# A fused token-mixing, attention and quantised feed-forward layer: parts of V and Q moved within a step, the setup reordered on all engines

## The diff under test

In a step of TensorE, Q's chunks 0 and 1 stay at the end, Q's chunks 2 and 3 go near the start of the following step, V's chunk 0 goes behind the head sums and its other chunks behind the second product; the transposes of xn move ahead of the head sums. VectorE, ScalarE and GpSimd get a new order in a step too. In the setup W2 is issued by ScalarE's queue, W2's evacuation stands behind the second norm of tile 0, the tables are built in other portions, and GpSimd takes deviations ahead of row coefficients. The single count of finished projections becomes one each for K, Q and V; the diff shows the core, without these waits.

```diff
@@ -121,7 +120,7 @@
...
-        LATE = (PAIRS - 4 * TP)
+        LATE = (PAIRS - 6 * TP)
...
@@ -132,7 +131,8 @@
...
-        prep = early2[:, 2304:4096].rearrange("p (a n) -> p a n", a=2)
+        prep = early2[:, 2304:4096 - P].rearrange("p (a n) -> p a n", a=2)
+        ones = early2[:, 4096 - P:4096]
...
@@ -289,8 +289,6 @@
                          w1.rearrange("(f p) d -> p f d", p=P)).then_inc(w1_in, 16)
             sp.dma_start(wqkv_sb[:, :, :], w_qkv.rearrange("(k p) n -> p k n", p=P)).then_inc(wqkv_in, 16)
             sp.dma_start(wout_sb[:, :, :], w_out.rearrange("(k p) n -> p k n", p=P)).then_inc(wout_in, 16)
-            sp.dma_start(w2_raw.rearrange("p (d f) -> p d f", d=DC),
-                         w2.rearrange("(d p) f -> p d f", p=P)).then_inc(w2_in, 16)
 
             sp.dma_start(tokens[N_ROWS:SEQ, :, :].rearrange("t c l -> c t l"), txt[:, :, :]).then_inc(txt_in, 16)
 
@@ -425,57 +423,73 @@
+            def numerator(t):
+
+                pool.wait_ge(qs_ready, t + 1)
+                pool.wait_ge(scanned, 2 * t + 2)
+                nc.gpsimd.tensor_tensor(by_seg(eqk[:, 0, :]), by_seg(eqk[:, 0, :]), scan_out[0], MULT).then_inc(num_ready, 1)
+
+            def deviation1(t):
+                rstd_of(t, mean1[:, 1:2], mv1, ve1, ve1_ready, rstd1, rstd1_ready)
+                shift_of(t, mean1[:, 0:1], rstd1, rstd1_ready, shift1, shift1_ready)
+
+            def deviation2(t):
+                rstd_of(t, mean2[:, 1:2], mv2, ve2, ve2_ready, rstd2, rstd2_ready)
+                shift_of(t, mean2[:, 0:1], rstd2, rstd2_ready, shift2, shift2_ready)
+
             def step(s, half, rows):
                 more = rows and (not is_static(s) or s < ROW_TILES - POOL_LEAD)
-                first = is_static(s) and s == -1
+                if has(s, 2):
+                    deviation1(s + 2)
+                if is_static(s) and s == 0:
+                    coefs(4, 0, 0)
+                    coefs(4, 0, 1)
                 if has(s, 0):
 
                     pool.wait_ge(xc_ready, s + 1)
                     if is_static(s):
                         pool.wait_ge(b2_in, 16)
                     nc.gpsimd.tensor_tensor(h1[:, half, :], h1[:, half, :], b2_bc, ADD).then_inc(h1b_ready, 1)
-                if more and not first:
+                if more:
+                    if is_static(s) and s == 1:
+                        pool.wait_ge(tables_ready, 2)
                     powers(s + POOL_LEAD, 1 - half, 0)
-                if has(s, 2) and (not is_static(s) or s > -2):
-                    rstd_of(s + 2, mean1[:, 1:2], mv1, ve1, ve1_ready, rstd1, rstd1_ready)
-                    shift_of(s + 2, mean1[:, 0:1], rstd1, rstd1_ready, shift1, shift1_ready)
-                if has(s, 1):
-
-                    pool.wait_ge(qs_ready, s + 2)
-                    pool.wait_ge(scanned, 2 * (s + 1) + 2)
-                    nc.gpsimd.tensor_tensor(by_seg(eqk[:, 0, :]), by_seg(eqk[:, 0, :]), scan_out[0], MULT).then_inc(num_ready, 1)
-                if more and not first:
+                if has(s, 1):
+                    numerator(s + 1)
+                if more:
                     powers(s + POOL_LEAD, 1 - half, 1)
                 if has(s, 0):
                     rstd(s, ve3, ve3_ready, rstd3, rstd3_ready)
                 if has(s, 1):
-                    rstd_of(s + 1, mean2[:, 1:2], mv2, ve2, ve2_ready, rstd2, rstd2_ready)
-                    shift_of(s + 1, mean2[:, 0:1], rstd2, rstd2_ready, shift2, shift2_ready)
-                if first:
-                    pool.wait_ge(tables_ready, 1)
-                    for r in range(2):
-                        powers(s + POOL_LEAD, 1 - half, r)
+                    deviation2(s + 1)
                 if more:
                     coefs(s + POOL_LEAD, 1 - half, 0)
                     coefs(s + POOL_LEAD, 1 - half, 1)
 
 
             pool.wait_ge(first_operands, 1)
-            for r in range(2):
-                powers(1, 1, r)
+            powers(1, 1, 0)
+            powers(1, 1, 1)
+            deviation1(0)
             pool.wait_ge(coef_ready, 1)
             coefs(1, 1, 0)
-            rstd_of(0, mean1[:, 1:2], mv1, ve1, ve1_ready, rstd1, rstd1_ready)
-            shift_of(0, mean1[:, 0:1], rstd1, rstd1_ready, shift1, shift1_ready)
             coefs(1, 1, 1)
             pool.wait_ge(second_tables, 1)
-            for r in range(2):
-                powers(2, 0, r)
+            powers(2, 0, 0)
+            powers(2, 0, 1)
             pool.wait_ge(w_abs_done, 8)
-            for r in range(2):
-                coefs(2, 0, r)
-            step(-2, 0, True)
-            step(-1, 1, True)
+            coefs(2, 0, 0)
+            deviation1(1)
+            numerator(0)
+            coefs(2, 0, 1)
+            powers(3, 1, 0)
+            deviation2(0)
+            powers(3, 1, 1)
+            coefs(3, 1, 0)
+            coefs(3, 1, 1)
+            pool.wait_ge(tables_ready, 1)
+            powers(4, 0, 0)
+            powers(4, 0, 1)
             all_steps(pool, step)
 
 
@@ -527,7 +541,8 @@
 
             def xT_out(t):
                 act.wait_ge(xn_T, t + 1)
-                wait_reuse(act, qkv_done, 3 * t)
+                wait_reuse(act, v_done, t)
+                wait_reuse(act, q_done, t)
                 nc.scalar.activation(xT[:, :, :], ps_t[:, :].rearrange("p (a n) -> p a n", a=DC),
                                      ACT.Copy).then_inc(xT_ready, 1)
 
@@ -600,82 +615,89 @@
 
                 if has(s, -1):
                     z3_out(s - 1, 0)
+                if has(s, 1):
+                    exps(s + 1, (1,))
+                if has(s, -1):
+                    z3_out(s - 1, 1)
+                if has(s, 2):
+                    norm1_apply(s + 2, half)
                 if has(s, 0):
                     z1_out(s)
-                if has(s, -1):
-                    z3_out(s - 1, 1)
                 if rows:
                     rows_out(s + K_LEAD)
-                if has(s, 0):
-                    gelu(s, 0)
-                if has(s, 2):
-                    norm1_apply(s + 2, half)
-                if has(s, 1) and has(s, 2):
-                    carry(s + 1)
-                if has(s, 1):
-                    den_out(s + 1)
                 if has(s, 2):
                     xT_out(s + 2)
                 if has(s, 0):
+                    gelu(s, 0)
+                if has(s, 1) and has(s, 2):
+                    carry(s + 1)
+                if has(s, 0):
                     gelu(s, 1)
+                if has(s, 1):
+                    den_out(s + 1)
+                if has(s, 0):
                     square3_of(s)
+                    z3_in(s)
                 if has(s, 2):
                     exps(s + 2, (0,))
                 if has(s, 1):
                     norm2_apply(s + 1, 1 - half)
-                if has(s, 0):
-                    z3_in(s)
-                if has(s, 2):
-                    exps(s + 2, (1,))
+
+            def spread_vector(dst, src, n, arrived):
+                act.dma_start(dst, src.rearrange("(a n) -> a n", a=1).to_broadcast([P, n])).then_inc(arrived, 16)
 
             act.wait_ge(planes_T, 2)
             nc.scalar.activation(g_T, ps_v[:, 0:2 * P].rearrange("p (a n) -> p a n", a=2), ACT.Copy
                                  ).then_inc(g_T_ready, 1)
             for j in range(4):
                 w_sum(0, j)
+            act.wait_ge(wqkv_in, 16)
+            act.dma_start(w2_raw.rearrange("p (d f) -> p d f", d=DC),
+                          w2.rearrange("(d p) f -> p d f", p=P)).then_inc(w2_in, 16)
             for j in range(3):
                 w_rescale(0, j)
             rows_out(0)
             w_rescale(0, 3)
+            norm1_apply(0, 0)
+            w_evacuate(0, 0)
+            xT_out(0)
+            w_evacuate(0, 1)
             w_sum(1, 0)
-            w_evacuate(0, 0)
-            w_evacuate(0, 1)
             w_sum(1, 1)
+            exps(0, (0,))
             w_evacuate(0, 2)
             w_evacuate(0, 3)
-            norm1_apply(0, 0)
-            xT_out(0)
             w_sum(1, 2)
+            exps(0, (1,))
             w_sum(1, 3)
-            w_evacuate(0, 4)
-            w_evacuate(0, 5)
-            exps(0, (0,))
-            w_evacuate(0, 6)
-            w_evacuate(0, 7)
-            exps(0, (1,))
             rows_out(1)
-            w_rescale(1, 0)
-            nc.scalar.activation(late_squares, squares[:, :, :, 4 * TP:PAIRS], ACT.Copy).then_inc(squares_out, 1)
+            for n in range(4, 8):
+                w_evacuate(0, n)
             nc.scalar.activation(ident_half, ident[:, :], ACT.Copy).then_inc(ident_ready, 1)
-
             carry(0)
             den_out(0)
             norm1_apply(1, 1)
             xT_out(1)
-            for j in range(1, 4):
+            nc.scalar.activation(late_squares, squares[:, :, :, 6 * TP:PAIRS], ACT.Copy).then_inc(squares_out, 1)
+            for j in range(3):
                 w_rescale(1, j)
+            norm2_apply(0, 0)
```

(168 more changed lines are left out.)

## The program it belongs to

```python
V = jnp.exp(dA_log[:, :, None] * l)
K = 2.0 * jnp.einsum('chn,hnl->chl', Ct, V).real            # token rows, (8, 256, 512)
h = jnp.concatenate([K, txt], axis=1)                        # (8, 333, 512)

def attn(x):                                                 # 16 heads of 32
    q, k, v = split(x @ w_qkv)
    q, k = elu(q) + 1, elu(k) + 1
    running_kv, running_ksum = decay_scan(k * v), decay_scan(k)
    den = clip(sum(q * running_ksum, per head), 1e-6, None)
    return (q * running_kv / den) @ w_out

def bitlinear(x, w, b):                                      # w to -1, 0, 1 by mean(|w|); x to int8 by max of its row
    return einsum('bsd,fd->bsf', activation_quant(x), weight_quant(w)) + b

def ffn(x):
    y = gelu(bitlinear(x, w1, b1))                           # 512 -> 2048
    return bitlinear(layernorm(y, gamma, beta), w2, b2)      # 2048 -> 512

h = h + attn(layernorm(h))
h = h + ffn(layernorm(h))
```

## Baseline

| | |
|---|---|
| time, median of 3 runs (range) | 749.22 us (748.1 to 749.41) |
| profiled execution, its time and its span | 748.35 us, 746.6 us |
| TensorE busy, share of the span | 593.7 us, 80% |
| VectorE busy | 539.1 us, 72% |
| ScalarE busy | 410.6 us, 55% |
| GpSimd busy | 339.8 us, 46% |
| TensorE busy from 20 to 50, 80 to 110, 146 to 200 us | 6.8, 12.4, 38.4 us |
| TensorE busy from 200 to 400, 600 to 700 us | 186.7, 93.7 us |

### Its profile

How to read it: one execution, slowest core, us unless ns; L and a number is a source line. 1 busy time by engine, 2 the same in 40 slices (tenths; PEclk the granted TensorE clock), 3 DMA queues, 4 the chain that set the end, 5 groups by cost and what they waited for, 6 DMA issues and landing times.

```text
span 746.6 us, 12898 instructions
## 1 busy us (share of the span) xinstructions
PE 593.7 (80%) x4800; PEld 442.3 (59%) x4800; DVE 539.1 (72%) x791; ACT 410.6 (55%) x521; POOL 339.8 (46%) x381
## 2 busy tenths in 40 slices
PE   2148278049999899898999999999999999999553
PEld 2038257028568577585685775877786777677221
DVE  5995332928888797786887967877877887787742
ACT  1576247025566655665556556657666665766342
POOL 0088920395685765855857758521211221121100
PEclk9558679659999999999999999999999999999876
DMA  6950103200101111011011110011010001000000
GB/s 231 411 201 2 29 15 151 62 0 16 39 20 29 29 29 28 15 27 36 20 28 28 28 28 17 28 44 30 15 29 21 11 27 28 14 14 16 15 14 11
DMA packets 29538, 34.28 MB, mean 46 GB/s; under 512 B 18004, under 2 KB 19412, under 8 KB 28604
## 3 DMA queue, kind: packets, MB, share of 16 engines
q1 hardware_dynamic: 28924, 30.37, 13.5%
q10 hardware_dynamic: 576, 3.41, 1.2%
HBM read 24.07 MB, written 10.96 MB: 47 GB/s over the span
## 4 chain that ended last, share of the span: by engine, by line
PE 35%; DVE 24%; issue 13%; ACT 5%; POOL 1%; DVEq 0%; ACTq 0%; POOLq 0%
PE bank L1179 9%; PE bank_pair L1152 7%; PE bank L1138 7%; DVE arena L922 6%; PE bank_qk L1124 6%; DVE small L926 6%; PE bank_qk L1162 2%; DVE attn_work L860 2%; DVE small L882 2%; ACT arena L579 1%; DVE attn_work L854 1%; PE bank L1021 1%; ACT xT L531 1%; ACT arena L565 1%; DVE attn_work L846 1%
## 5 line engine op out<-in xcount | busy, mean ns | idle before, releaser
L1124 PEld LDWEIGHTS bank_qk<-xT,wqkv_sb 128*128 128x128 f32 x1344 | 157.2, 194 | 19.5 <-issue 10.2
L1124 PE MATMUL bank_qk<-xT,wqkv_sb 128*128 128x128 f32 x1344 | 161.5, 279 | 5.4 <-ACT xT L531 5.3
L904 DVE SCALAR_TENSOR_TENSOR arena<-bank_pair,small,arena 128x1024 f32<-128x1024 f32 x42 | 53.8, 1281 | 68.0 <-PE bank_pair L1152 68.0
L1138 PE MATMUL bank<-w2T,arena 128*128 128x512 bf16 x336 | 88.6, 400 | 7.0 <-ACT arena L565 7.0
L426 POOL TENSOR_TENSOR small<-small 128x1 f32<-128x1 f32 x63 | 35.0, 555 | 125.8 <-DVE small L917 122.5
L1152 PE MATMUL bank_pair<-w1T,arena 128*128 128x512 bf16 x336 | 90.0, 416 | 1.5 <-ACT arena L572 0.8
L597 ACT ACTIVATE arena<-arena 128x1024 f32<-128x1024 f32 x42 | 44.2, 1053 | 74.6 <-DVE arena L904 74.6
L1179 PE MATMUL bank<-wout_sb,arena 128*128 128x512 f32 x168 | 78.1, 609 | 2.2 <-DVE arena L874 2.2
L1124 PE MATMUL bank<-xT,wqkv_sb 128*128 128x128 f32 x672 | 78.6, 275 | 0.0
L1124 PEld LDWEIGHTS bank<-xT,wqkv_sb 128*128 128x128 f32 x672 | 76.7, 192 | 0.1
L387 POOL TENSOR_TENSOR kprod<-tab 128x512 f32 (+1 forms) x30 | 43.4, 1445 | 70.8 <-DVE tab L766 35.4
(11 more groups left out here) (159 smaller groups left out, 1109.0 us busy)
## 6 DMA issues: line engine op xcount, KB each, us to landing
arena<-in_L_ffn_w_dram SPq DMA_DIRECT2D x2, 4096.0 KB, 22.0
h_sb<-token_rows SPq DMA_DIRECT2D x21, 256.0 KB
out_dram<-arena SPq DMA_DIRECT2D x20, 256.0 KB
token_rows<-kst SPq DMA_DIRECT2D x16, 256.0 KB, 2.6
wqkv_sb<-in_L_attn_w_qkv_dram SPq DMA_DIRECT2D x1, 3072.0 KB, 24.7
token_rows<-in_txt_dram SPq DMA_DIRECT2D x1, 1232.0 KB
w1T<-in_x_dram SPq DMA_DIRECT2D x1, 1024.0 KB, 5.5
wout_sb<-in_L_attn_w_out_dram SPq DMA_DIRECT2D x1, 1024.0 KB, 19.1
```

The source lines that it names most:

```text
L904: V.scalar_tensor_tensor(g_ff[:, part], pair[:, :], r1, b1_bc[:, part], MULT, ADD).then_inc(gpre_ready, 1)
L1124: ins = nc.tensor.matmul(bank[:, f * P:(f + 1) * P], wqkv_sb[:, k, w0 + f * P:w0 + (f + 1) * P], xT[:, k, :], start=(k == 0), stop=(k == D ...
L1138: ins = nc.tensor.matmul(ps_o[:, :], yqT[:, f, :], w2T[:, f, :], start=(f == 0), stop=(f == FC - 1))
```

## Expected

TensorE was taken to bound the steady steps, with nothing net gained there; the setup gives 5 + 19 + 10 = 34 us, the end costs 2, so 749 - 32 = 717, taken as 716 us, range 695 to 734.

## On the chip

Slower: a run takes 13.0% more time than it did.

The kernel takes 846.04 us after the change (median of 4 runs, 844.39 to 848.34), against 748.79 us before on the same chip: a ratio of 1.130, 95% interval 1.127 to 1.133. It is 97 us slower, where 33 us less was forecast.

The account below looks back on a forecast made before the run.

Parts of the forecast that it names:

- I expect these to cancel: Steady steps: TensorE's 1.3 to 2 us back a step offsets deviation and application exposed ahead of scale1, over some 20 steps.
- TensorE bounds the steady steps: Steady steps: TensorE is the limit, waiting 1.65 us for the query sum and 0.33 us for xT; late step 0.93 us.
- The waits that V and Q were meant to fill: TensorE's steps: Q's last chunks at the start and V's in the middle cover its waits, giving 1.3 to 2 us each.
- The setup was forecast to give 34 us: Setup: deviation of tile 1 earlier 5 us, second norm of tile 0 and tables 19, deviation of tile 2 10.
- TensorE's three waits of 17.67, 19.32 and 10.19 us: TensorE in the setup: 47.2 us together, of which about 5, 19 and 10 us were expected to go.
- Two small terms: Last tile pays about 2 us more; W2 on ScalarE's queue arrives as before.
- The forecast's strongest way to the other side: Steps: exposed deviation and V's blocks lengthen each of 20 by 2.2 us, 44 together, to 760 us; slower given 0.06.

## Looking back

### Why the prediction failed

The main cause: the new orders of the steps make VectorE stand 11.6 us in a step with token rows, where it stood 6.1 us before and 3.6 us with the same setup, GpSimd's new order and the old step orders on the other three engines. VectorE's own work is about the same in all of them (22.6, 24.0 and 23.0 us), so the step grows from 26.6 to 34.1 us. With the new setup and GpSimd's new order but TensorE, VectorE and ScalarE in their old step orders the kernel took 705.34 us; with the new step orders it took 846.04 us. They cost 141 us. VectorE's longest waits in one step, in the kernel before, then with the new setup and GpSimd's new order alone:

```profile
313.70 1.28 DVE L904 SCALAR_TENSOR_TENSOR arena<-bank_pair,small,arena 128x1024 f32<-128x1024 f32 x1 [3.79 <-PE bank_pair L1152]
...
321.18 0.69 DVE L878 TENSOR_TENSOR arena<-h_sb,bank 128x512 f32<-128x512 f32 x1 [1.84 <-PE bank L1179]
```

```profile
309.90 1.28 DVE L927 SCALAR_TENSOR_TENSOR arena<-bank_pair,small,arena 128x1024 f32<-128x1024 f32 x1 [1.82 <-PE bank_pair L1177]
```

**"I expect these to cancel" was the step that failed.** The forecast set 1.3 to 2 us a step given back by TensorE against an exposed deviation of the second norm of about the same size, and so counted nothing net in the steps. The 18 steps between the head sums of tile 2 and of the last tile took 105.8 us more than before, 5.9 us each. VectorE's timeline names the waits, against the kernel with the old step orders and the new setup: 3.84 us for the second norm's application, new; 7.7 us instead of 2.3 us for the two halves of the first product; about 1.3 us less for the division and the output product. Together they are 8 us more of waiting. The deviation was only one station of a loop:

- The second norm stands behind the third norm's scaling, and ScalarE applies it behind the third norm's scaling (2.38 us), a table load (1.28 us), K's exponential and its Relu (1.0 us).
- The first norm of the next tile comes later by that, and its application (which gives xn) stands ahead of z1's copy on ScalarE. That copy brings the first product's transposed input out of PSUM, so the first product of another tile waits for the norm.
- Xn's transposes, the head sums and a chunk of V stand between the halves of the first product and wait for the same xn.

Moving z1's copy ahead on ScalarE alone brought 846 to 817 us. Moving the second norm's application ahead alone brought nothing (845 us), but with z1's copy moved too it brought 817 to 793 us. Putting the first product's halves close together brought 768 us. A link off the longest way shows no gain until that way is shortened. These three links are 78 of the 141 us. The other 63 us were not divided further by runs, and their cause stays open. In the kernel at 768 us VectorE still stood 2.2 us for the second norm, 0.8 us for K's exponentials, 1.0 us for the third norm's rstd and 1.9 us for the second product, none of which stands in a step of the kernel at 705 us beyond 0.5 us. The second norm's place in VectorE's order was not moved back alone.

**"TensorE bounds the steady steps" held for the old orders and not for the new ones.** From 300 to 420 us TensorE was busy 112.3 of 120 us before (94%; the 80% of the page is over the whole span, with the setup), 118.8 us with the new setup and GpSimd's new order, and 95.2 us with the new step orders, where it stands 5.98 us in a step for ScalarE. Each engine runs its order once per step and the engines wait for each other in a ring, so a new order makes a new longest way round that ring, and the bound read from the old one says nothing of it. VectorE's round before was 24.0 us of work and 6.1 us of waits, 5.6 us of them for products of TensorE.

**The waits that V and Q were meant to fill needed no filling, and were worth more than their length.** With the new setup and GpSimd's new order alone the head sums followed without a wait and the projection waited 0.25 us, with V and Q where they were. Before, the head sums waited 1.65 us, and they and the three blocks of products behind them, up to xn's transposes, took 6.03 us, at a granted clock of 0.67 in the first 5.17 us; without the wait they took 4.33 us at 1.00. The 1.65 us and these 1.70 us are nearly all of the 3.44 us by which the step fell, from 30.08 to 26.64 us; the forecast had put 1.3 to 2 us on these waits. The first product's second half in TensorE's timeline, before and then without the wait:

```profile
310.91 2.67 PE L1152 MATMUL bank_pair<-w1T,arena 128*128 128x512 bf16 x8
```

```profile
307.97 1.89 PE L1177 MATMUL bank_pair<-w1T,arena 128*128 128x512 bf16 x8
```

**The place of V was not free either.** With the old step orders and V alone moved ahead of the spread, the kernel took 784.12 us instead of 705.34 us. V's 3.84 us of matmuls became a wait of 4.24 us of VectorE's division. The split of Q alone cost 3.4 us (708.79 us).

**The setup was forecast to give 34 us and gave 19.** The new setup with all step orders as before, GpSimd's too from step 1 on, took 730.14 us. The stations did move: in the change tile 1's deviation came 9.2 us earlier (5 were counted) and the second norm of tile 0 15.5 us earlier (19 were counted). But the stations were summed as though each gain reached the end. Of TensorE's three waits of 17.67, 19.32 and 10.19 us the first and the third were gone in the kernel at 730.14 us; the second, counted as 19 us, still lasted 13.10 us, and new waits of 7.48 and 3.95 us for VectorE's division stood ahead of two output products. At tile 1's head sums 9.4 us had arrived, at tile 2's 14.8 us. In the change itself only 7.4 us were left there, because the new order of step 0 put a new wait into it: TensorE stood 17.77 us for z1's copy, queued behind the application of the first norm of tile 2, whose sums VectorE took only behind the tables, which it built until 133.2 us.

**GpSimd's order in the steps was given no price, and was worth 25 us.** With it the kernel went from 730.14 to 705.34 us. In its old order its products of powers ran beside VectorE's scans and query sum; a pair of scans took 4.12 us and the query sum 1.48 us, with the new order 3.10 and 0.66 us. With the old order the head sums waited 1.67 us for that sum in a step with token rows, with the new one not at all. The forecast took durations from the rows as fixed.

**Two small terms held.** The last part after the final head sums took 1.6 us more (2 were counted). W2 on ScalarE's queue landed 16.7 us after its issue at 31.1 us (22.0 us was the median of the two weights before), and ScalarE, which reads it first, did so at 60.14 us, so nothing waited for it.

**The forecast's strongest way to the other side** (exposed deviation and blocks of V ahead of the first product's second half, 2.2 us in each of 20 steps, 760 us) named stations that do lie on the loop. Its price was too small, 2.2 against 5.9 us a step, and it left out z1's copy on ScalarE, which alone was worth 29 us; the chance of 0.06 for a slower kernel was too low. The forecast had said that VectorE's order closes a loop; that loop should have been followed through one step, engine by engine.

### What to carry to other kernels

When engines run fixed orders in a software pipeline and wait for each other, take one step of the timeline of the engine whose order the loop passes through, and split it into work and named waits; a moved operation is free only if it lies on no long way round the ring. Read a busy share in a steady step and not over the whole span (94% here, beside 80%), and take the bound that it shows as a bound of this order: a new order has to be followed round again. Before filling an engine's wait with work, find what ends the wait: here another order on a third engine removed it. Test a change that has a setup part and a step part by halves, since a gain of 43.5 us was hidden here under a loss of 141 us.

### What the runs showed of the hardware

VectorE's and GpSimd's operations slow each other when they run together. With GpSimd's products of powers beside them, a pair of VectorE's scans took 4.12 us and the query sum 1.48 us, and the products took 2.04 and 1.51 us; alone, a scan took 1.29 us, the query sum 0.66 to 0.69 us, and a product 1.07 us. The Trainium skill, page "SBUF — State Buffer", section "SBUF: two separate sides", says that the two engines share a pair of ports that is locked for a whole instruction, so that the other fully blocks, when VectorE reads two inputs from SBUF and GpSimd reads SBUF. The rows of the kernel with the old GpSimd order agree: the operations end in turns, the scans at 321.68, a product at 322.54, the query sum at 323.09 and the next product at 324.02 us, so that the last three end 0.86, 0.55 and 0.93 us behind the one ahead, less than they take alone. Their added length in these rows can be read as waiting.

TensorE's clock fell behind waits and added to the loop. After the wait of 5.98 us in the new kernel the eight matmuls of the first half took 3.35 us, at a granted clock of 0.56 of full speed in that stretch, near the lower of the two levels (1.2 GHz); the second half, right behind other matmuls, ran at 1.00 (2.4 GHz), with 1.89 us for its matmuls. In the kernel before, behind the wait of 1.65 us, the clock was 0.67 over 5.17 us, nearer the lower level, and the same work took 1.70 us longer than without the wait. From 300 to 420 us the mean was 0.96 before, 0.91 in the new kernel and 1.00 with the new setup and GpSimd's new order alone.
